# Two sparse attention layers on one core: gathers in a new order, and part of the second layer's VectorE work moved to TensorE and ScalarE

**Trace summary.** One profiled execution on the slowest core, in us unless ns is written; L12 is line 12 of the kernel. 1 busy time (PEld: TensorE's weight loads), 2 busy tenths in 40 slices (PEclk: granted clock), 3 DMA queues, 4 the chain that ended last, 5 costly groups with the idle time before them and its releaser, 6 DMA issues.

```text
span 654.8 us, 9849 instructions
## 1 busy us (share of the span) xinstructions
PE 399.8 (61%) x3012; PEld 274.8 (42%) x3043; DVE 481.7 (74%) x2172; ACT 408.3 (62%) x424; POOL 299.5 (46%) x335
## 2 busy tenths in 40 slices
PE   2465475767668696777677765866382521546654
PEld 0111233344436263544455443635271521546653
DVE  0176178798988798979898996979847413579994
ACT  3667778999999789979889979973221100022232
POOL 6001660515151332406076674747777767777000
PEclk9657577999998889978979998867856755657777
DMA  9999999999999999999999999942222232234222
GB/s 327 413 419 421 419 368 406 383 408 407 409 408 407 370 350 392 400 407 373 367 403 369 403 398 409 397 181 55 68 70 54 71 99 53 55 103 127 75 81 83
DMA packets 37767, 186.78 MB, mean 285 GB/s; under 512 B 7888, under 2 KB 8144, under 8 KB 18896
## 3 DMA queue, kind: packets, MB, share of 16 engines
q1 hardware_dynamic: 28496, 167.02, 64.8%
q0 software_dynamic: 9216, 19.11, 10.2%
HBM read 179.73 MB, written 6.37 MB: 284 GB/s over the span
## 4 chain that ended last, share of the span: by engine, by line
DVE 41%; DMA 14%; PE 12%; POOL 11%; issue 10%; ACT 10%; SPq 2%; DVEq 0%; ACTq 0%; POOLq 0%
DMA arena<-in_adj 13%; POOL arena L808 6%; ACT arena L862 6%; PE K L1424 4%; DVE keys L1018 3%; DVE G L1129 2%; ACT R_all L891 2%; POOL X L800 2%; DVE RTp L1188 2%; POOL arena L800 2%; DVE stats L1226 1%; POOL E L808 1%; PE G L1637 1%; DVE cand L1048 1%; DVE X L1368 1%
## 5 line engine op out<-in xcount | busy, mean ns | idle before, releaser
L862 ACT ACTIVATE arena<-arena,half_c 128x2048 fp8e4<-128x2048 int32 x144 | 283.7, 1999 | 38.0 <-DMA arena<-in_adj 35.9
L800 POOL DMA_INDIRECT X<-in_L_gnn_input,idx_all x132 | 125.8, 953 | 203.9 <-DVE idx_near L1100 167.0
L1424 PE MATMUL K<-arena,bits 128*128 128x512 fp8e4 x576 | 168.0, 431 | 47.4 <-DVE keys L1018 24.2
L808 POOL DMA_INDIRECT arena<-table,idx_near x96 | 92.5, 964 | 30.3 <-issue 29.0
L1424 PEld LDWEIGHTS K<-arena,bits 128*128 128x128 bf16 x576 | 58.9, 108 | 91.1 <-ACT arena L862 28.5
L1018 DVE MAX8 keys<-K 128x8 int32<-128x128 f32 x192 | 42.4, 281 | 41.4 <-PE K L1424 41.4
L808 POOL DMA_INDIRECT E<-table,idx_near x48 | 45.6, 949 | 14.6 <-issue 14.6
L1517 PE MATMUL W<-X,RTp 128*128 128x128 f32 x240 | 35.9, 289 | 4.6 <-DVE RTp L1188 3.5
L1436 PE MATMUL G<-g,R_all 128*128 128x128 bf16 x324 | 26.5, 234 | 19.8 <-DVE g L1151 14.3
L891 ACT CAST R_all<-G 128x512 fp8e4<-128x512 f32 x36 | 19.8, 585 | 28.4 <-remote 14.9
L824 POOL TENSOR_TENSOR E<-E 128x3072 f32<-128x3072 f32 (+3 forms) x4 | 12.9, 3223 | 51.4 <-DMA E<-in_L_gnn_input 51.2
(11 more groups left out here) (255 smaller groups left out, 988.0 us busy)
## 6 DMA issues: line engine op xcount, KB each, us to landing
arena<-in_adj SPq DMA_DIRECT2D x144, 1024.0 KB, 10.8
table<-hs SPq DMA_DIRECT2D x12, 262.0 KB, 10.0
hs<-table SPq DMA_DIRECT2D x12, 262.0 KB, 2.8
E<-in_L_gnn_input SPq DMA_DIRECT2D x3, 1024.0 KB, 15.0
out_x<-x_all SPq DMA_DIRECT2D x12, 256.0 KB, 2.0
x_all<-in_x SPq DMA_DIRECT2D x1, 2560.0 KB, 14.1
X<-in_L_gnn_input,idx_all POOLq DMA_INDIRECT x132, 6.2
arena<-table,idx_near POOLq DMA_INDIRECT x96, 2.5
```

Source lines behind the costliest of these rows:

```text
L800: pool.indirect_dma_start(out=x_of(b)[:, e, :], out_offset=None, in_=inp, in_offset=bass.IndirectOffsetOnAxis(ap=idx_all[:, at:at + 1], ax ...
L808: pool.indirect_dma_start(out=E[g][:, t, :], out_offset=None, in_=tables[g], in_offset=bass.IndirectOffsetOnAxis(ap=idx_near[:, t, g:g + 1 ...
L862: nc.scalar.activation(sign[:, load % RING, :], ring[:, load % RING, :], ACT.Sign, bias=half_c[:], scale=1.0, saturate=False).then_inc(sig ...
L1424: last = mm(bank_[:], bits[:, third * TB + j, :], sign[:, load % RING, j * FOLD:(j + 1) * FOLD], start=False, stop=(third == G - 1 and j = ...
```

**Old kernel.**

| | us |
|---|---|
| median of 3 runs | 656.26 (655.9 to 657.52) |
| the profiled execution's own time | 656.63 |
| its span in the profile | 654.8 |
| TensorE busy | 399.8 (61%) |
| VectorE busy | 481.7 (74%) |
| ScalarE busy | 408.3 (62%) |
| GpSimd busy | 299.5 (46%) |

**Computes.**

```python
def reference(x, adj, inp, weight, W, a):
    h = relu(layernorm(x))
    scores = where(adj > 0, h @ weight @ inp.T, NEG_PAD)
    x = x + softmax(scores / 0.07, axis=1) @ inp

    h = relu(layernorm(x)) @ W
    e = leaky_relu((h @ a[:128])[:, None] + (h @ a[128:])[None, :], 0.2)
    valid = (adj > 0) & (h.sum(axis=1) != 0)[None, :]
    att = where(valid, softmax(where(valid, e, -1e9), axis=1), 0)
    attention = where(att >= 1e-4, att, 0) * valid.sum(axis=1)[:, None]
    attention = where((att.max(axis=1) > 1e-4)[:, None], attention, 0)
    return x + elu(h + attention @ h)
```

**Change tried.**

- The sign buffers are four instead of five. The room so freed, with a little added, holds the first eight records of E1, outside the ring.
- The records of the first third are gathered in another order: 8 in iteration 7, 12 in each of 8 and 9, 4 in 10, ahead of the block's neighbours, then 4 and 4 behind the neighbours of 10 and 11. The first eight of E1 come in iteration 11, ahead of the neighbours; the next eight right after the last fold, and all the rest ahead of the wait for the last third's table. The table stores are put two loads earlier in SyncE's queue.
- Second layer: the own row `h2`, the own score and the penalty are added by TensorE (matmuls with an identity into the same PSUM bank) and no longer by VectorE. ELU reads PSUM directly. Six of the 12 scalings for each odd `j` go to ScalarE. The queues of VectorE, ScalarE and TensorE have a new order in the round.
- In `decode` one shift of three levels each is left out, since the product takes the masked exponent with a smaller factor.

```diff
+    SIGNS = 4
+    BY_ACT = 6
...
-                    if n >= 4:
-                        store(n - 4)
+                            if n >= 4 and u * G + third == 9:
+                                store(n - 4)
...
-                EARLY = 8
                 for n in range(1, NB):
-                    neighbours(n - 1, 0, BG)
-                    if n == EARLY:
+                    if n == 7:
                         pool.wait_ge(inp_summed, 1)
                         third_stored(0)
-                    if n >= EARLY:
-                        for k in range(3):
-                            first = 12 * (n - EARLY) + 4 * k
-                            if first + 4 <= FROM[n]:
-                                pool.wait_ge(folded, min((FROM[n] + SIZES[n]) * G + 2 * k + 2, T * G))
-                                records(0, first, first + 4)
+                        records(0, 0, 8)
+                    if n == 8:
+                        records(0, 8, 20)
+                    if n == 9:
+                        records(0, 20, 32)
+                    if n == 10:
+                        records(0, 32, 36)
+                    if n == 11:
+                        third_stored(1)
+                        records(1, 0, Q)
+                    neighbours(n - 1, 0, BG)
+                    if n == 10:
+                        records(0, 36, 40)
+                    if n == 11:
+                        records(0, 40, 44)
                 pool.wait_ge(folded, T * G)
-                third_stored(1)
-                records(1, 0, 12)
+                records(1, Q, 2 * Q)
                 neighbours(NB - 1, 0, BG)
-                records(1, 12, 5 * Q)
+                records(1, 2 * Q, T)
                 records(0, FROM[NB - 1], T)
                 third_stored(2)
-                records(2, 0, 2 * Q)
-                records(1, 5 * Q, T)
-                records(2, 2 * Q, T)
+                records(2, 0, T)
...
                 def elu_parts(j):
-                    act.wait_ge(z_r, j + 1)
-                    link(nc.scalar.activation(zr[j % 2], z[j % 2], ACT.Relu, bias=zero_c[:], scale=-1.0))
+                    wait(act, out_r, j - 1)
+                    act.wait_ge(att2_r, j + 1)
+                    nc.scalar.activation(zr[j % 2], quads(att2[j % 4]), ACT.Relu, bias=zero_c[:], scale=-1.0).then_inc(neg_r, 1)
+                    act.wait_ge(neg_r, j + 1)
                     nc.scalar.activation(zr[j % 2], zr[j % 2], ACT.Exp, bias=zero_c[:], scale=-1.0).then_inc(e_r, 1)
+
+                def scale_last_edges(i):
+
+                    act.wait_ge(w_act_r, i + 1)
+                    wait(act, att2_r, 2 * i)
+                    for e in range(BG - BY_ACT, BG):
+                        last = nc.scalar.activation(RTp2[1][:, e, :], RT_all[:, (2 * i + 1) * BG + e, :], ACT.Copy,
+                                                    scale=w_act[:, e - BG + BY_ACT:e - BG + BY_ACT + 1])
+                    last.then_inc(scaled_r, 1)
...
                 for i in range(NQ + 2):
+                    if 0 <= i - 2:
+                        elu_parts(2 * (i - 2))
                     if 0 <= i - 1 < NQ:
                         exponent2_of_edges(i - 1)
+                        scale_last_edges(i - 1)
                     if 0 <= i - 2:
-                        elu_parts(2 * (i - 2))
+                        elu_parts(2 * (i - 2) + 1)
                     if i < NQ:
                         exponent2(i)
-                    if 0 <= i - 2:
-                        elu_parts(2 * (i - 2) + 1)
...
-                    link(tt(sc2, sc2, src_all[:, rows8(i)].unsqueeze(2).broadcast_to([P, Q, SLOTS]), ALU.add))
                     link(stt(sc2, sc2, ALPHA, sc2, ALU.mult, ALU.max))
-                    link(tt(sc2, sc2, pen_all[:, rows8(i), :], ALU.add))
...
-                    tt(z[j % 2], quads(att2[j % 4]), h2[j % 2], ALU.add).then_inc(z_r, 1)
+                    n_e = BG if j % 2 == 0 else BG - BY_ACT
+                    tt(RTp2[j % 2][:, 0:n_e], RT_all[:, bass.ds(j * BG, n_e), :],
+                       w[:, 0:n_e].unsqueeze(2).broadcast_to([P, n_e, P]), ALU.mult).then_inc(RTp2_r, 1)
...
                     if e2:
-                        add_own(2 * (i - 2))
+                        result(2 * (i - 2))
+                    if e1:
+                        weights2(i - 1)
+                        shares2(2 * (i - 1))
                     if i < NQ:
                         centre2(i)
                     if e1:
-                        weights2(i - 1)
-                        shares2(2 * (i - 1))
-                    if e2:
-                        add_own(2 * (i - 2) + 1)
-                        result(2 * (i - 2))
+                        shares2(2 * (i - 1) + 1)
                     if i < NQ:
                         norm2(i)
-                    if e1:
-                        shares2(2 * (i - 1) + 1)
                     if e2:
                         result(2 * (i - 2) + 1)
...
                 def rows2(i):
 
+                    pe.wait_ge(src_r, 1)
+                    wait(pe, cen2, i - 1)
+                    parts = S2[i % 2][:, 0:Q * RW].rearrange("p (t c s) -> p t c s", t=Q, c=PIECES)
+                    mm(parts, ident_b[:], src3[:, rows8(i), :].unsqueeze(3).broadcast_to([P, Q, PIECES, SLOTS]),
+                       start=True, stop=False)
+                    mm(parts[:, :, 0, :], ident_b[:], pen_all[:, rows8(i), :], start=False, stop=False)
                     pe.wait_ge(take_r, i + 1)
...
                 def attend2(j):
 
                     pe.wait_ge(RTp2_r, j + 1)
-                    wait(pe, z_r, j - 3)
+                    if j % 2 == 1:
+                        pe.wait_ge(scaled_r, j // 2 + 1)
+                    wait(pe, out_r, j - 3)
+                    pe.wait_ge(h2_r[j % 2], 16 * sum(len(halves(k)) for k in range(j % 2, j + 1, 2)))
                     for t in range(B):
+                        mm(att2[j % 4][:, t * D:(t + 1) * D], ident[:], h2[j % 2][:, t, :], start=True, stop=False)
...
                 for i in range(NQ + 2):
-                    if 0 <= i - 1 < NQ:
-                        edge_shares2(i - 1)
-                    if 0 <= i - 2:
-                        attend2(2 * (i - 2) + 1)
                     if i < NQ:
                         rows2(i)
                     if 0 <= i - 1 < NQ:
                         attend2(2 * (i - 1))
+                    if i < NQ:
+                        edge_shares2(i)
+                    if 0 <= i - 1 < NQ:
+                        attend2(2 * (i - 1) + 1)
```

More of the change, by code:

```diff
@@ L479, in fast_path @@
         E0 = sb("E0", [P, T, REC])
-        arena = sb("arena", [P, max(2 * T * REC, RING * THIRD * 5 // 4)])
+        arena = sb("arena", [P, RING * THIRD + SIGNS * THIRD // 4 + Q * REC])
         inp_sb = E0[:].rearrange("p t c -> p (t c)")[:, 0:T * D].rearrange("p (t d) -> p t d", d=D)
@@ L483, in fast_path, with E @@
         ring = arena[:, 0:at_sign].bitcast(I32).rearrange("p (r c) -> p r c", r=RING)
-        sign = arena[:, at_sign:RING * THIRD * 5 // 4].bitcast(F8).rearrange("p (r c) -> p r c", r=RING)
-        E = [E0[:]] + [arena[:, i * T * REC:(i + 1) * T * REC].rearrange("p (t c) -> p t c", c=REC) for i in range(2)]
-        X_late = arena[:, T * REC:T * REC + BG * D].rearrange("p (e d) -> p e d", d=D)
+        at_early = at_sign + SIGNS * THIRD // 4
+        sign = arena[:, at_sign:at_early].bitcast(F8).rearrange("p (r c) -> p r c", r=SIGNS)
+        at_E1 = at_early - (T - Q) * REC
+        def E(g, first, count):
+            if g == 0:
+                return E0[:, first:first + count, :]
+            at = first * REC if g == 2 else at_E1 + (first - Q) * REC if first >= Q else at_early + first * REC
+            return arena[:, at:at + count * REC].rearrange("p (t c) -> p t c", c=REC)
+        X_late = arena[:, 0:BG * D].rearrange("p (e d) -> p e d", d=D)
         R_all = sb("R_all", [P, T * G, P], F8)
@@ L503, in fast_path @@
         col_f = sb("col_f", [P, B * NKEY])
-        exp_i = sb("exp_i", [P, B * NKEY], I32)
         top_i = sb("top_i", [P, B * NKEY], I32)
@@ L560, in fast_path @@
         step_of = sb("step_of", [P, P], BF16)
+        ident_b = sb("ident_b", [P, P], BF16)
+        src3 = sb("src3", [P, T, PIECES], BF16)
+        src_w = sb("src_w", [P, T])
+        w_act = sb("w_act", [P, BY_ACT])
         ones = sb("ones", [P, P])
@@ L612, in fast_path @@
         h2_r = [sem("h2_r0"), sem("h2_r1")]
-        take_r, rows2_r, cen2, ex2_r, pk_r, shares2_r, d2_r, exp2_e_r, RTp2_r, att2_r, z_r, e_r, out_r, out_stored = (
+        take_r, rows2_r, cen2, ex2_r, pk_r, shares2_r, d2_r, exp2_e_r, RTp2_r, att2_r, src_r, neg_r, w_act_r, scaled_r, e_r, out_r, out_stored = (
             sem(s) for s in ("take_r", "rows2_r", "cen2", "ex2_r", "pk_r", "shares2_r", "d2_r", "exp2_e_r", "RTp2_r",
-                             "att2_r", "z_r", "e_r", "out_r", "out_stored"))
```

(65 more changed lines are left out.)

**Estimate beforehand.** From 430 us on, GpSimd's queue (one gather every 1.25 us) was taken as the first bound, then VectorE in the second layer. Gains of 12 + 6 + 0.7 - 1.5, some 17 us, gave 638.5 us, range 631 to 646.

**After the run.** New time over old: 0.966, so faster.

| | us | ratio to before, 95% interval |
|---|---|---|
| before, median of 3 | 656.26 | |
| after, median of 3 | 634.3 (633.75 to 635.14) | 0.966 [0.964, 0.969] |
| span of the profiled execution, before and after | 654.8 and 633.4 | |

The change saves 22 us, and the traces show 21.4 of span. Some 2 us of the 22 can be this scatter.

The account below looks back on a forecast made before the run.

Parts of the forecast that it names:

- The last neighbours start 7.3 us sooner, the last third's table lands near 527, and GpSimd starts the last third near 531: GpSimd's queue: only four plus eight records stand ahead of the last neighbours; the last third starts some 2 us sooner.
- The third round begins near 563.5 instead of 575.6, 12 us sooner: Second layer: the second third's eight records no longer stand between, so its third round starts about 12 us earlier.
- 1.5 us lost to twelve more records in the full DMA stream: Adjacency stream: twelve more records cost 1.5 us, where the DMA engines are full.
- A round loses 2.9 us of VectorE's work and gets 0.9 back by waits, 12.5 us: Second layer: VectorE sheds additions and scaling work, 0.9 is given back, rounds take 12.5 us; three rounds give 6 us.
- The strongest way to slower, first half: Stream: waits for stored tables ahead of neighbours hold up each block's scores; with the second half, about 661 us; slower 0.04.
- The strongest way to slower, second half: Second layer: new TensorE and ScalarE queue order makes VectorE wait every round; with the first half, about 661 us.
- The rest, from the last round on, gives 0.7 us: End of the kernel: the last rows give 0.7 us.

**Why the prediction was right, and which of its terms were off.**

The prediction was 638.5 us with a range of 631 to 646, and the time is 634.3: right in direction and in most of its steps. The 22 us have two main causes, and each was shown by putting it back alone. The gathers' new order in GpSimd's queue makes the third of the six rounds of the second layer start earlier: with only the old order of gathers put back the kernel took 641.9 us, 7.6 more. The second layer's rounds are shorter, 12.1 us instead of 14.5, since VectorE has 2.5 us less work in each: with only the old second layer put back it took 646.2 us, 11.9 more. (These medians are from other sessions than the 634.3 and some 2 us less certain against it.) The second gain needs a part that looks like detail, the new order of VectorE's and ScalarE's queues: with the moved work and the old order of the queues the kernel took 650.2 us, slower than with the old second layer as a whole.

In the spans of single profiled executions (654.8 before, 633.4 changed) the two are worth 9.3 and 11.5 of 21.4 us. The 0.6 left over is too small to be read: further executions of the kernel before had spans from 650.0 to 655.4, and medians of 653.9 and 654.2 against 656.3.

In what follows, `take` is VectorE's splitting of the gathered records at the start of a round, and the row scores are TensorE's short product that follows from it.

- *The last neighbours start 7.3 us sooner, the last third's table lands near 527, and GpSimd starts the last third near 531.* Measured: 469.85 us (7.95 sooner), 528.1 and 530.76. Right in the numbers. The prediction let the last neighbours' indices set the first of them; they were complete at 468.04, and it was GpSimd's own queue, one gather each 1.25 us without a gap. With the eight gathers of the second third taken out of the stream again the last third started 6.4 us later and the kernel took 640.9 us (span 639.7); some 1.6 of the 6.4 came from indices that were later in that execution.
- *The third round begins near 563.5 instead of 575.6, 12 us sooner.* Measured: its `take` ends 13.3 us sooner (562.9 against 576.2). The size is right, the reasons only in part. The ten us for eight gathers that no longer stand between are not a gain of ten: with them put back between, the last third started 5.4 us earlier, at its table's landing, and the third round came only 5.6 us later (span 637.9, 4.5 over; median 640.7, 6.4 over). And about 3 us came from ahead of the gathers: with GpSimd's old queue and the rest changed, the last third started at 530.7 instead of 533.9. The single trace of the kernel before can't say how much of this is scatter.
- *1.5 us lost to twelve more records in the full DMA stream.* This step failed. No loss is seen: the last conversion of the stream starts at 435.97 us instead of 438.38, and in seven traces with the changed stream at 434.5 to 437.6.
- *A round loses 2.9 us of VectorE's work and gets 0.9 back by waits, 12.5 us.* Measured 12.1 us in two rounds and 12.8 in the one ahead of them, so three rounds gave 7.0 us where 6 were forecast. VectorE's busy time fell by 2.5 us in a round (13.85 to 11.37), and there was nearly no give-back: it has 0.7 us free in the two later rounds, as before (0.65), and 1.5 in the first. With ScalarE's six scalings put back on VectorE the two later rounds grew by 0.65 us, as its busy time did by 0.77, and the kernel took 636.3 us. The terms that were mis-sized are the work (2.5 for 2.9) and above all the 0.9 for waits.
- *The strongest way to slower, first half: the waits for stored tables, now in front of the neighbours, hold up each block.* A little of it came. GpSimd stood 10.87 us for the second third's table until 429.90, issued its eight records, and reached the neighbours of the last block but one at 439.88, 4.8 us behind their indices and 2.5 us later than before (437.35). The last block's neighbours came 7.95 us sooner even so.
- *The strongest way to slower, second half: the new order of TensorE's and ScalarE's queues makes VectorE wait in every round.* It was the old order that did. With the work moved and the order of the queues left as it was, rounds took 17.2, 16.0 and 14.9 us and the kernel 650.2. TensorE's order is not even new: its loop begins at another place, but the sequence of its products is the same in both kernels. The row scores stand behind a whole attention in both, for 3.3 us in a round of the old order and for 3.0 us in one of the changed kernel. In the old order VectorE needs them at once and waited 2.7 to 3.0 us a round; in the new one it first adds a result and makes the scaling that the next attention needs (1.75 us), and does not wait for them. In the old order that scaling comes late and leaves TensorE 4.5 us a round without work, and the attention behind that began at a granted clock of 0.50 to 0.52 and took 6.4, 5.3 and 6.3 us, where at 1.00 it took 3.8. Before the change none of this showed: VectorE had the longer work, and the third round began with 9.45 us of waiting for records, in which TensorE caught up. With the records in time and the old second layer that round took 17.7 us instead of 14.7. So the prediction had the sum of the work nearly right, but took the order of the queues for a risk, when it was what the gain depends on.
- *The rest, from the last round on, gives 0.7 us.* Measured 1.1 (34.6 to 33.5).

The terms of the forecast add up to 17.2 us, 4.2 less than the 21.4 of span: 1.3 in the start of the third round, 1.5 in the loss that did not come, 1.0 in the three rounds and 0.4 behind them. All four fell on the same side.

Open stays what moved the end of the stream, which of VectorE's and ScalarE's orders matters, and how much of the old order's price is the low clock.

**What to carry to other kernels.**

When one engine issues all the gathers at a fixed pace (1.25 us each here), count its queue from the last moment at which it stood idle: what is moved in front of a wait costs nothing only as far as there was a wait, so eight gathers moved there saved 6.4 us by the medians (4.5 of span) and not 10. Work moved from the busiest engine to another is won in full only if the busiest engine has something else to do while the short product that it needs next stands in the other's queue, and if it hands out early what the other waits for. Look at its order before moving anything, since the same move made the kernel slower in the old order. When two loops look like two orders, write them out over a few rounds: they can be one and the same. A stage that begins with a long wait hides such waits, and shows them only once the long one is gone.

**What the runs showed that was not expected.**

- A kernel with 2.4 us less work a round on the busiest engine (11.46 against 13.89 in the third of the three rounds) was slower: 647.7 us of span with the new work in the old order, 644.9 with the old work in the old order.
- The first of the three rounds took 17.7 us with the old second layer once its records came in time, against 14.8 and 14.6 in the next two.
- The granted clock of TensorE was 0.63 to 0.77 in the three rounds before and 0.86 to 1.00 after, between its two levels (0.5 is 1.2 GHz, 1 is 2.4 GHz), with its busy time up from 8.5 to 8.9 us a round to 9.4 to 11.6 us of a shorter round. In the changed kernel it did not set the round: the two rounds at 0.86 and at 1.00 both took 12.1 us. With the moved work in the old order, where TensorE stood 4.5 us in each round, the attention behind the gap ran at 0.50 and 0.51 for 5.2 us in two of the three rounds.
